# Attention products cut into 32-row quadrants, one PSUM bank per quadrant

## The edit

`attend` now contracts 32 rows at a time: for every chunk, tile, head and quadrant one matmul with 32 by 64 stationary values and 32 moving columns, 96 in place of 24. Quadrant q writes to bank q of one four-bank tensor (`four_ps`, made of the former bd_ps and turn_ps), for all heads. The probabilities are turned by one instruction over 128 partitions, and the zeroed buffer is gone. There is one signal when the whole of attend is done, in place of four; `attention_hi` reads its chunk across four banks; `attention_lo` waits for all four of those and runs as 12 instructions of 128 columns, tile by tile, with a signal for each tile, for which `project` waits tile by tile. `turn_u` and gate part 0 wait for all of `attention_lo`.

```diff
--- before.py
+++ after.py
@@ -162,7 +162,7 @@
             dve.tensor_copy(gap_cols[:], bias_gap[:].unsqueeze(2).broadcast_to([P, PAIRS, P])).then_inc(gap_ready, 1)
 
             dve.wait_ge(projected, 1)
-            dve.wait_ge(zeroed, 4)
+            dve.wait_ge(zeroed, 3)
             for par in range(2):
                 rows = slice(par * DH, (par + 1) * DH)
                 dve.tensor_copy(sb["rk"][rows, :, par, :], proj_ps[rows, 1, 0:DC * IMAGES].rearrange("p (c r) -> p c r", c=DC)
@@ -265,7 +265,6 @@
             pool.memset(sb["half"][:], -0.5).then_inc(zeroed, 1)
             pool.memset(sb["rk"][:], 0.0).then_inc(zeroed, 1)
             pool.memset(sb["kT"][:], 0.0).then_inc(zeroed, 1)
-            pool.memset(sb["probsT"][:], 0.0).then_inc(zeroed, 1)
 
         @block.tensor
         def _(pe):
@@ -392,9 +391,9 @@
         counting = sb["counting"]
         chosen = sb["chosen"]
         wide_ps = ctx.enter_context(nc.psum_tensor("wide_ps", [P, 2, D], F32))
-        turn_ps = ctx.enter_context(nc.psum_tensor("turn_ps", [P, 2, D], F32))
+        four_ps = ctx.enter_context(nc.psum_tensor("four_ps", [P, QUADS, D], F32))
+        bd_ps, turn_ps = four_ps[:, 0:2, :], four_ps[:, 2:4, :]
         ac_ps = ctx.enter_context(nc.psum_tensor("ac_ps", [P, 2, D], F32))
-        bd_ps = ctx.enter_context(nc.psum_tensor("bd_ps", [P, 2, D], F32))
 
         x_loaded = sb["x_loaded"]
         names = """x_peaked x_bound_mm x_scaling x_his x_los tok_mm h_ready stats_ready coef_work coef_ready u_ready resid_ready uT_mm w_his w_los
@@ -418,9 +417,13 @@
 
             return (turn_ps if c < 2 else ac_ps)[:, c % 2, 0:GTOK]
 
-        def attn_bank(c):
-
-            return (bd_ps if c < 2 else turn_ps)[:, c % 2, 0:GTOK]
+        def attended(c):
+
+            return four_ps[:, :, c * TPG * IMAGES:(c + 1) * TPG * IMAGES].rearrange("p q (t i) -> p q t i", t=TPG)
+
+        def by_quad(x):
+
+            return x.rearrange("p (t q i) -> p q t i", t=TPG, q=QUADS)
 
         gate_ps = bd_ps[:, :, 0:TPG * IMAGES]
 
@@ -457,7 +460,7 @@
                     if c == 0:
                         pe.wait_ge(s["u_ready"], TPG * g + TPG)
                     if c < 2 and not first:
-                        pe.wait_ge(s["attn_los"], DC * (g - 1) + c + 3)
+                        pe.wait_ge(s["attn_los"], TPG * (g - 1) + TPG)
                     elif not first:
                         pe.wait_ge(s["sum_ready"], g)
                     for t in range(TPG):
@@ -485,6 +488,8 @@
 
             def gate(g, part):
 
+                if part == 0:
+                    hold_until(pe, [(s["attn_los"], TPG * g + TPG)], pe_passed)
                 x_hi, x_lo = ((wT_hi, wT_lo), (attnT_hi, attnT_lo))[part]
                 for c in range(DC):
                     for half in (x_hi, x_lo):
@@ -540,25 +545,23 @@
             def attend(g):
 
                 pe.wait_ge(s["v_ready"], TPG * g + TPG)
-                pe.wait_ge(s["probsT_ready"], QUADS * g + QUADS)
+                pe.wait_ge(s["probsT_ready"], g + 1)
+                pe.wait_ge(s["qk_ready"], 2 * DC * g + 2 * DC)
+                pe.wait_ge(s["bd_ready"], g + 1)
                 for c in range(DC):
-                    if c >= 2:
-                        pe.wait_ge(s["qk_ready"], 2 * DC * g + c + 5)
-                    else:
-                        pe.wait_ge(s["bd_ready"], g + 1)
-                    for par in range(2):
-                        head = 2 * c + par
-                        for t in range(TPG):
-                            blk = ((c // 2 * TPG + t) * 2 + c % 2) * 2 + par
-                            last = pe.matmul(attn_bank(c)[par * DH:(par + 1) * DH, t * P:(t + 1) * P],
-                                             v[:, t, head * DH:(head + 1) * DH], probsT[:, blk, :], start=True, stop=True)
-                    last.then_inc(s["pv_mm"], 1)
+                    for t in range(TPG):
+                        for par in range(2):
+                            head, blk, at = 2 * c + par, ((c // 2 * TPG + t) * 2 + c % 2) * 2 + par, (c * TPG + t) * IMAGES
+                            for q in range(QUADS):
+                                rows = slice(q * IMAGES, (q + 1) * IMAGES)
+                                last = pe.matmul(four_ps[par * DH:(par + 1) * DH, q, at:at + IMAGES], v[rows, t, head * DH:(head + 1) * DH],
+                                                 probsT[rows, blk, :], start=True, stop=True)
+                last.then_inc(s["pv_mm"], 1)
 
             def project(g, last_group, tiles):
 
-                if tiles[0] == 0:
-                    pe.wait_ge(s["attn_los"], DC * g + DC)
                 for t in tiles:
+                    pe.wait_ge(s["attn_los"], TPG * g + t + 1)
                     if t == 2:
                         pe.wait_ge(s["h2_ready"], TPG * g + 1)
                     elif last_group:
@@ -662,8 +665,8 @@
                 act.activation(scores[:], scores[:], ACT.Exp, scale=DH ** -0.5).then_inc(s["exped"], 1)
 
             def attention_hi(g, c):
-                act.wait_ge(s["pv_mm"], DC * g + c + 1)
-                act.activation(attnT_hi[:, c, :], attn_bank(c), ACT.Identity,
+                act.wait_ge(s["pv_mm"], g + 1)
+                act.activation(by_quad(attnT_hi[:, c, :]), attended(c), ACT.Identity,
                                bias=sb["qkv_b"][:, 2 * DC + c:2 * DC + c + 1]).then_inc(s["attn_his"], 1)
 
             def step(i, first, last):
@@ -848,7 +851,7 @@
             def scores_max(g):
                 dve.wait_ge(s["ac_mm"], 2 * g + 2)
                 dve.wait_ge(s["bd_shifted"], 16 * QUADS * g + 16 * QUADS)
-                wait(dve, s["probsT_ready"], QUADS * g)
+                wait(dve, s["probsT_ready"], g)
                 dve.tensor_add(scores[:].rearrange("p (a k) j -> p a k j", a=2),
                                ac_ps[:, :, 0:GTOK].rearrange("p a (k j) -> p a k j", j=IMAGES),
                                bd[:].rearrange("p j (a k) -> p a k j", a=2)).then_inc(s["sum_ready"], 1)
@@ -866,18 +869,20 @@
             def turn_probs(g):
 
                 dve.wait_ge(s["probs_ready"], g + 1)
-                wait(dve, s["pv_mm"], DC * g)
-                for q in range(QUADS):
-                    rows = slice(q * IMAGES, (q + 1) * IMAGES)
-                    dve.transpose(probsT[rows, :, rows], scores[rows, :, :]).then_inc(s["probsT_ready"], 1)
+                wait(dve, s["pv_mm"], g)
+                dve.transpose(probsT[:], scores[:]).then_inc(s["probsT_ready"], 1)
 
             def attention_lo(g):
-                for c in range(DC):
-                    dve.wait_ge(s["attn_his"], DC * g + c + 1)
-                    dve.scalar_tensor_tensor(out=attnT_lo[:, c, :], in0=attn_bank(c),
-                                             scalar=sb["qkv_b"][:, 2 * DC + c:2 * DC + c + 1],
-                                             in1=attnT_hi[:, c, :], op0=ALU.add, op1=ALU.subtract
-                                             ).then_inc(s["attn_los"], 1)
+
+                dve.wait_ge(s["attn_his"], DC * g + DC)
+                for t in range(TPG):
+                    for c in range(DC):
+                        cols = slice(t * P, (t + 1) * P)
+                        last = dve.scalar_tensor_tensor(out=attnT_lo[:, c, cols].rearrange("p (q i) -> p q i", q=QUADS), in0=attended(c)[:, :, t, :],
+                                                        scalar=sb["qkv_b"][:, 2 * DC + c:2 * DC + c + 1],
+                                                        in1=attnT_hi[:, c, cols].rearrange("p (q i) -> p q i", q=QUADS),
+                                                        op0=ALU.add, op1=ALU.subtract)
+                    last.then_inc(s["attn_los"], 1)
 
             def residual(g, tiles):
 
@@ -1497,7 +1502,7 @@
             hold(first, "gate_w", [P, 2, DC, 2, EXPERTS], F16)
             hold(first, "gate_b", [P, EXPERTS])
             hold(first, "half", [P, TPG])
-            hold(first, "probsT", [P, BLOCKS, P])
+            hold(first, "probsT", [P, BLOCKS, IMAGES])
             hold(first, "x_raw", [P, TPG, KC * P])
             sb["x_loaded"] = [first.enter_context(nc.semaphore(f"x_loaded{t}")) for t in range(TPG)]
             prepare(nc, io, sb)
```

## The program it belongs to

```python
heads = einsum('ibd,ed->ibe', wn, Wqkv)
q_h, k_h, v_h = split(heads, 3)                 # 8 heads of 64
AC = einsum('ibnd,jbnd->ijbn', q_h + r_w_bias, k_h)
BD = rel_shift(einsum('ibnd,jnd->ijbn', q_h + r_r_bias, r_k))
attn_prob = softmax((AC + BD) * scale, axis=1)  # over 32 images j
attn_vec = einsum('ijbn,jbnd->ibnd', attn_prob, v_h)
return w + einsum('ibe,de->ibd', attn_vec, Wo)
```

## Where the time went without the edit

| | |
|---|---|
| median of 3 executions | 3188.39 us (3186.59 to 3188.52) |
| profiled execution, and its span | 3189.34 us, 3187.6 us |
| PE busy | 3064.8 us, 96% of the span |
| DVE, ACT, POOL busy | 68%, 39%, 33% |
| attend on PE, two banks (L553), busy in all | 87.7 us and 84.0 us |
| idle of PE ahead of attend, all 48 groups | 6.9 us |
| idle of PE ahead of project, waiting for attnT_lo | 1.3 us |
| idle of PE ahead of turn_u, waiting for u | 4.8 us |
| the four turns of the probabilities (L872), one group | 3.97 us on DVE |

### One profiled run, no edit

How to read it: one execution, slowest core, us unless ns; L and a number is a source line. 1 busy time by engine, 2 the same in 40 slices (tenths; PEclk the granted TensorE clock), 3 DMA queues, 4 the chain that set the end, 5 groups by cost and what they waited for, 6 DMA issues and landing times. The chain is left out here.

```text
span 3187.6 us, 77100 instructions
## 1 busy us (share of the span) xinstructions
PE 3064.8 (96%) x29520; PEld 1728.7 (54%) x29520; DVE 2180.4 (68%) x3902; ACT 1242.8 (39%) x1915; POOL 1041.5 (33%) x1874
## 2 busy tenths in 40 slices
PE   4999999999999999999999999999999939999998
PEld 3555555555555555555555555555555525555554
DVE  5576667676666666666767666666667576777776
ACT  2434343444444343434344444444343442222221
POOL 1132222222222223122222222222313226776776
PEclk8999999999999999999999999999999979999999
DMA  4122231313132222223131313132222226257222
GB/s 167 57 92 102 74 118 69 108 69 108 69 108 74 103 81 95 95 82 112 69 113 69 108 69 108 71 105 78 98 92 84 74 116 211 57 171 253 64 64 69
DMA packets 148762, 312.54 MB, mean 98 GB/s; under 512 B 37773, under 2 KB 38413, under 8 KB 146161
## 3 DMA queue, kind: packets, MB, share of 16 engines
q1 hardware_dynamic: 109296, 259.40, 23.1%
q0 software_dynamic: 39424, 52.57, 5.3%
HBM read 219.17 MB, written 178.96 MB: 125 GB/s over the span
## 5 line engine op out<-in xcount | busy, mean ns | idle before, releaser
L431 PE MATMUL turn_ps<-wT_hi,qkv_hi_sb 128*128 128x384 f16 x1536 | 502.4, 327 | 4.7 <-DVE wT_lo L781 1.2
L432 PE MATMUL turn_ps<-wT_lo,qkv_hi_sb 128*128 128x384 f16 x1536 | 501.6, 327 | 0.0
L433 PE MATMUL turn_ps<-wT_hi,qkv_lo_sb 128*128 128x384 f16 x1536 | 501.6, 327 | 0.0
L431 PE MATMUL wide_ps<-tok_hi_sb,x_hi 128*128 128x512 f16 x864 | 328.6, 380 | 3.5 <-DVE x_lo L760 3.5
L432 PE MATMUL wide_ps<-tok_lo_sb,x_hi 128*128 128x512 f16 x864 | 328.0, 380 | 0.0
L433 PE MATMUL wide_ps<-tok_hi_sb,x_lo 128*128 128x512 f16 x864 | 328.0, 380 | 0.0
L638 ACT ACTIVATE kT_sb<-turn_ps,qkv_b_sb,down_sb 64x384 f32<-64x384 f32 x384 | 256.1, 667 | 97.9 <-PE turn_ps L433 94.0
L1006 POOL TENSOR_TENSOR kept<-coef,xf_sb 128x3 f32<-128x3 f32 x48 | 9.3, 194 | 855.1 <-DVE xf_sb L817 855.1
L1385 PE MATMUL prod<-w_hi_sb,xT_hi 128*128 128x512 f16 x704 | 267.3, 380 | 0.2 <-DVE xT_lo L1337 0.2
L1386 PE MATMUL prod<-w_lo_sb,xT_hi 128*128 128x512 f16 x704 | 267.3, 380 | 0.0
L1387 PE MATMUL prod<-w_hi_sb,xT_lo 128*128 128x512 f16 x704 | 267.3, 380 | 0.0
(11 more groups left out here) (230 smaller groups left out, 6084.1 us busy)
## 6 DMA issues: line engine op xcount, KB each, us to landing
x_raw_sb<-in_patches SPq DMA_DIRECT2D x144, 384.0 KB, 5.0
token_rows<-xf_sb SPq DMA_DIRECT2D x48, 774.0 KB, 5.8
token_rows<-resid_sb SPq DMA_DIRECT2D x48, 768.0 KB, 3.6
out_rows<-resid_sb SPq DMA_DIRECT2D x48, 768.0 KB, 4.0
shift_scratch<-bd SPq DMA_DIRECT2D x48, 384.0 KB, 2.3
bd<-shift_scratch SPq DMA_DIRECT2D x192, 96.0 KB, 2.2
piece<-in_expert_pieces SPq DMA_DIRECT2D x48, 341.5 KB, 3.2
w_raw_sb<-in_expert_wT SPq DMA_DIRECT2D x16, 1024.0 KB, 6.6
```

The lines of the kernel that those rows point to most:

```text
L431: pe.matmul(out, a_hi, b_hi, start=first, stop=False)
L432: pe.matmul(out, a_hi, b_lo, start=False, stop=False)
L433: return pe.matmul(out, a_lo, b_hi, start=False, stop=last)
```

## Measured

Change in run time: -0.86%.

The kernel takes 3159.34 us, the median of 4 executions (3157.89 to 3161.17), where before it takes 3188.45 us: a ratio of 0.9914, 95% interval 0.9901 to 0.9926. That is 29 us less.

The account below looks back on a forecast made before the run. PE was taken to bound the kernel: 1.1 us less and 0.9 us more, so 0.2 to 0.3 us a group over 47 groups, plus about 3 us in the last, near 15 us less: 3173 us, range 3148 to 3228.

Parts of the forecast that it names:

- PE bounds the loop, so its stages add: Whole loop: PE is busy 96% of the span, so a group changes with PE's own work and any new PE wait.
- Attend would cost 10 ns a record: Attend on PE: 192 records at an estimated 10 ns, 1.9 us in place of 3.05 us, 1.1 us less a group.
- The faster turn of the probabilities: DVE's turns ahead of attend: three saved, off PE's path except in the last group, about 3 us there.
- The new wait of PE for the last u: PE at the turn of u: some 0.9 us a group of new wait, as tokens of tile 2 come later.
- 5.7 us behind attend: DVE's tokens of tile 2: predicted start after attend, where before they began 4.0 us behind it.
- ACT's four evictions: ACT behind attend: begin only when all of attend is done, 0.62 us each, 2.5 us.
- DVE's 12 short instructions: DVE after all four evictions: about 3 us, an estimate, where four instructions took 2.2 us.
- a lead of 0.8 us: Last u before the change: done at 1222.15, 0.8 us ahead of PE's turn at 1222.93.
- Slower, if the pace stayed at 16 ns: Rival in attend: weight loads or issue hold 16 ns, attend stays 3.1 us, about 3230 us; slower by over 0.2%: 0.34.

## Afterwards

### Why the prediction held in direction and was half the size

The main cause of the 29 us is that attend on PE, the engine that bounds the loop, went from 3.05 us to 2.05 us a group, because its small matmuls run side by side in eight pieces of the array: four quadrants of 32 rows, each in two halves of 64 columns. It moves as many columns as before, 6144 a group (192 records of 32 in place of 48 of 128), so there is no less to stream. With the same matmuls in an order in which two pieces alternate, attend takes 5.12 us at full clock, over the kernel its records are busy 277.9 us in place of 102.5 us, and the kernel takes 3405.7 us. With four pieces in turn attend takes 2.81 us and the kernel 3200.7 us, slower than the 3188 us before. The Trainium skill, "TensorEngine Tiling (Array Packing)", Tiling Modes, says that different tiles can load weights and multiply in parallel, and lists eight tiles of 32 rows by 64 columns; these times agree.

- **PE bounds the loop, so its stages add.** Right. PE is busy 96% of the span before and after. Attend 1.00 us shorter and the turn of the next group's activations 0.40 us later make 0.60 us; the groups came 0.625 us closer together, 29.4 us over 47.
- **Attend would cost 10 ns a record, 1.9 us, and save 1.1 us.** Nearly right: 10.7 ns, 2.05 us, 1.00 us. The figure was an estimate from the 16 ns of the position scores, at half their columns and twice their pieces. That it came so close is in part luck, as no run shows what sets the 10.7 ns. The Trainium skill, "TensorE: Matmul & The Clock Gate", Part 3, Measured speedup vs the span model, gives about 4 ns of issue for each further tile; here it is 10.7 ns from one record to the next, and the measurement decides.
- **The faster turn of the probabilities would matter only in the last group.** Right. With four turns of 32 rows in place of the one of 128 the kernel took 3165.49 us: the groups stayed 51.24 us apart, and only the wait ahead of the last attend grew, from 3.9 us to 6.8 us.
- **The new wait of PE for the last u would be 0.9 us.** The place and the mechanism were right, the size was wrong: it is 0.33 us of idle, 0.40 us in all, and this term is why 15 us were forecast where 29 us came. The prediction let DVE's tokens of tile 2, on which the last u hangs, begin 5.7 us behind attend, and they began 5.24 us behind it, so it had 0.5 us too much. ACT's four evictions had been put at 0.62 us each, 2.5 us, because before they stood in pairs of 1.24 us. There, however, PE set that pace: an eviction lasts 0.58 us, and each waited for its own chunk of attend, which came every 0.66 us. With all four ready at once they took 1.99 us. DVE's 12 short instructions, put at 3 us, took 3.19 us; the 0.2 us that the 5.7 us hold beyond these two terms are not accounted for in the prediction. Against a lead of 0.8 us that u had had, an error of half a microsecond halved the wait.
- **What the wait is worth.** With the tokens of tile 2 taken ahead of the last four of DVE's 12 instructions, the wait is gone and the kernel takes 3142.17 us, 17 us less than with the change alone. So the change brought PE about 47 us (47 times 1.00), and its coarser hand-over took 17 to 19 us of it (measured, and 47 times 0.40). The Trainium skill, "TensorEngine Tiling (Array Packing)", PSUM Bottleneck, warns that tiling speeds up TensorE but not the copying out of PSUM; the trace agrees, with 1.99 us of ACT and then 3.19 us of DVE behind 2.05 us of attend.
- **Slower, if the pace stayed at 16 ns.** This was a real danger: at 14.6 ns, in the order with four pieces, the kernel took 3200.7 us, slower than before.

### What to carry to other kernels

Where matmuls with few rows and columns are cut into pieces of the array, the order of the loops decides: let neighbours go to as many different pieces as there are, and compare the start of the stage with that of the next one, not busy times. Then look at who takes the result out: one signal at the end moves all evictions behind the stage, and what stands behind them in an engine's order can become the next wait; do first what the bounding engine needs next. A pitch read from a row is the cost of an instruction only if the engine did not wait for each one.

### What the runs showed of the hardware

- Small f32 records (32 rows, 64 stationary and 32 moving columns, weights loaded for each) follow each other the faster the more pieces of the array neighbours go to: at full clock 26.7 ns a record with two pieces taking turns, 14.6 ns with four, 10.7 ns with eight.
- Work that keeps PE busy by the records can still lower its clock. With two pieces taking turns PE was busy through all 6.1 us of an attend, and yet the granted clock was 0.81 in it and 0.50 in the 4 us behind it; with eight pieces it was 1.00 in attend and behind it:

```profile
1198.87:1200.90 2.03, 2.03 (x193) 2.00 (x192) 1.69 (x4) 0.00 (x0) 0.00 (x0) 1.00 0.00 0
1200.92:1204.80 3.88, 3.88 (x24) 1.78 (x19) 1.75 (x7) 3.50 (x6) 2.06 (x6) 1.00 0.00 0
```

- A turn of 32 by 32 blocks on DVE takes as long over 128 partitions (0.98 us for 768 columns) as over 32 (3.97 us for four).
